# Attention: the next unit's keys and values loaded in eight pieces, one at each query block

## The edit

Each query block i of a unit now loads the i-th eighth of the next unit's K and V, after the divide of block i-1 and ahead of the block's moves of maxima. TensorE waits for the pieces as they are needed: piece j ahead of the maxima of the next unit's block j (j < 4), all eight at the start of a unit. A piece of K is six transfers of 32 KB and a piece of V one of 256 KB; a whole load was six of 256 KB and one of 2048 KB.

```diff
                 for r in range(GROUPS):
                     u, after, other = b * GROUPS + r, (b + 1) % IMAGES if r else b, 1 - r
-                    kv_due, summed_due = worked_out(sp, (u + KV_FIRST) * KV_COUNT), worked_out(sp, step(u, 0))
-                    sp.wait_ge(ones_loaded, ONES_COUNT)
-                    sp.wait_ge(kv_loaded, kv_due)
-                    sp.wait_ge(summed, summed_due)
-                    load_kv(after, other, 0, QBLOCKS)
                     for i in range(QBLOCKS):
                         n = block_of(u, i)
                         if i:
                             divide(b, r, i - 1, block_of(u, i - 1))
+                        kv_due, summed_due = worked_out(sp, (n + KV_FIRST) * KV_COUNT), worked_out(sp, step(u, STEPS[i]))
+                        sp.wait_ge(ones_loaded, ONES_COUNT)
+                        sp.wait_ge(kv_loaded, kv_due)
+                        sp.wait_ge(summed, summed_due)
+                        load_kv(after, other, i, i + 1)
                         for x in range(STEPS[i], STEPS[i + 1]):
                             for k, j in turned_in(x):
                                 move_maxima(target(u, k), j)
...
-                        if j == 0:
-                            pe.wait_ge(kv_loaded, (u + (KV_FIRST + 1)) * KV_COUNT)
+                        if j < AHEAD:
+                            pe.wait_ge(kv_loaded, (block_of(u, j) + (KV_FIRST + 1)) * KV_COUNT)
...
                     u = b * GROUPS + r
+                    pe.wait_ge(kv_loaded, (block_of(u, 0) + KV_FIRST) * KV_COUNT)
                     for x, (i, y) in enumerate(PLACES):
```

More of the change, by code:

```diff
@@ L1361, in _ @@
             sp.wait_ge(q_loaded, Q_COUNT * (UNITS * QBLOCKS + QBLOCKS))
-            sp.wait_ge(kv_loaded, KV_COUNT * (UNITS + KV_FIRST))
+            sp.wait_ge(kv_loaded, KV_COUNT * (UNITS * QBLOCKS + KV_FIRST))
         @block.tensor
```

## The program it belongs to

```python
B, T, C = Bt, Tt, Ct = t.shape            # 4 images, 4096 tokens, 128 channels
qkv = x @ w_attn
q, k, v = split and reshaped to 8 heads of 16
att = jnp.einsum('bqhd,bkhd->bhqk', q, k) / sqrt(16)
att = softmax(where(causal, att, -inf))
out = jnp.einsum('bhqk,bkhd->bqhd', att, v).reshape(Bt, Tt, Ct)
return out @ w_proj
```

## Baseline

| | |
|---|---|
| time, median of 3 runs | 8756.42 us (8751.63 to 8762.56) |
| the profiled execution | 8769.88 us, its span 8767.9 us |
| attention | from about 4.9 ms to 8.24 ms of the span |
| DMA share, 5000 to 8260 us | 0.11 |
| DMA share and granted clock, 5418 to 5437 us | 0.77 and 0.63 |
| granted clock, 5437 to 5460 us, and 5460 to 5800 us | 0.86 and 0.98 |
| whole load of V (2048 KB), issue to landing | 17.6 us, eight times |
| wait of the reciprocal for the sums, 5005 to 5060 us | 5.3 us, once |
| the same, 5418 to 5440 us | 18.1 us, once |
| the same, 5795 to 5850 us | 24.3 us in two waits, the longest 12.4 us |
| the same, 6200 to 6260 us | 17.9 us, once |

### One profiled run, no edit

How to read it: one execution, slowest core, us unless ns; L and a number is a source line. 1 busy time by engine, 2 the same in 40 slices (tenths; PEclk the granted TensorE clock), 3 DMA queues, 4 the chain that set the end, 5 groups by cost and what they waited for, 6 DMA issues and landing times. The chain is left out here.

```text
span 8767.9 us, 142458 instructions
## 1 busy us (share of the span) xinstructions
PE 6836.0 (78%) x41552; PEld 2540.4 (29%) x41584; DVE 7065.1 (81%) x6838; ACT 5092.2 (58%) x7567; POOL 3680.1 (42%) x1881
## 2 busy tenths in 40 slices
PE   7977777777777777777655498989898988889777
PEld 2322222222222222222222222222222222222344
DVE  2129999999999999999755687878787877878688
ACT  2335555555555555555444277767776767777522
POOL 0018888888888888888600000000000000000166
PEclk9989999999999999999877699999999999999999
DMA  3234444444444444444455301010101011110122
GB/s 102 73 138 162 165 168 167 168 166 159 166 169 169 167 166 161 166 168 165 163 189 191 103 19 32 16 36 13 38 12 36 12 39 20 30 33 18 34 67 68
DMA packets 381056, 906.54 MB, mean 103 GB/s; under 512 B 65594, under 2 KB 154554, under 8 KB 377802
## 3 DMA queue, kind: packets, MB, share of 16 engines
q1 hardware_dynamic: 380636, 900.85, 31.4%
HBM read 747.68 MB, written 152.99 MB: 103 GB/s over the span
## 5 line engine op out<-in xcount | busy, mean ns | idle before, releaser
L1554 DVE TENSOR_REDUCE at_top<-at_ring 128x2 f32<-128x1024 f32 (+2 forms) x2384 | 2608.1, 1129 | 460.1 <-PE at_ring L1374 237.3
L1499 ACT ACTIVATE at_weights<-at_ring,d 128x1024 f32<-128x1024 f32 (+3 forms) x2304 | 2340.7, 1041 | 824.8 <-PE at_ring L1397 461.2
L733 POOL TENSOR_TENSOR ss_drive<-ss_b_sb,ss_dx 128x1024 f32<-128x1024 f32 x1028 | 2409.3, 2356 | 409.5 <-DVE ss_h L827 364.7
L827 DVE TENSOR_TENSOR_SCAN ss_h<-ss_ps_decay,ss_carry,ss_drive 128x1024 f32<-128x1024 f32 x1025 | 2403.8, 2345 | 64.9 <-POOL ss_drive L733 60.2
L654 ACT ACTIVATE ss_ps_decay<-ss_delta,d 128x512 f32 (+1 forms) x2053 | 1399.5, 682 | 1378.8 <-DVE ss_h L827 1378.8
L539 PE MATMUL ss_ps_y<-ss_hc,c 128*128 128x512 f32 x4104 | 1993.0, 606 | 136.9 <-POOL ss_bc L782 136.9
L1547 POOL TENSOR_TENSOR at_o_out<-at_o_sb,at_inverse 128x512 f32<-128x512 f32 x64 | 81.3, 1271 | 3840.1 <-DMA at_inverse<-shares 3840.1
L1446 PE MATMUL at_ps_o<-at_weights,at_v_sb 128*32 128x256 f32 (+2 forms) x16896 | 1393.9, 402 | 14.1 <-ACT at_weights L1499 12.5
L836 DVE TENSOR_TENSOR ss_hc<-ss_h,ss_ps_c 128x1024 f32<-128x1024 f32 x1025 | 1251.5, 1221 | 89.1 <-PE ss_ps_c L529 51.2
L529 PE MATMUL ss_ps_c<-ss_bc,c 96*128 (+1 forms) x2052 | 636.2, 392 | 783.8 <-DVE ss_hc L836 763.0
L1384 PE MATMUL at_ring<-at_k_sb,at_q_sb 48*128 48x512 f16 (+3 forms) x4768 | 915.8, 382 | 275.1 <-ACT at_weights L1499 153.1
(11 more groups left out here) (195 smaller groups left out, 6208.9 us busy)
## 6 DMA issues: line engine op xcount, KB each, us to landing
ss_b_sb<-b_rows SPq DMA_DIRECT2D x1032, 512.0 KB, 3.7
cb_y<-scan_out SPq DMA_DIRECT2D x20, 2048.0 KB, 10.3
ss_x_in<-scan_in SPq DMA_DIRECT2D x66, 512.0 KB, 5.8
scan_in<-cf_dir SPq DMA_DIRECT2D x16, 2048.0 KB, 6.9
scan_out<-ss_y_sb SPq DMA_DIRECT2D x64, 512.0 KB, 5.8
ex_att<-attended SPq DMA_DIRECT2D x68, 256.0 KB, 2.8
values<-cb_v_sb SPq DMA_DIRECT2D x64, 256.0 KB, 2.2
at_v_sb<-values SPq DMA_DIRECT2D x8, 2048.0 KB, 17.6
```

The lines of the kernel that those rows point to most:

```text
L733: nc.gpsimd.tensor_tensor(drive[:, n % RING, :], b_sb[:, n % RING, :], dx[:, ds(half(q), STEP)], ALU.mult).then_inc(driven, 1)
L827: nc.vector.tensor_tensor_scan(h[:, n % 2, :], decay_of(n), drive[:, n % RING, :], initial=carry[:, ds(((q % SCAN_CHUNKS + SCAN_CHUNKS - 1 ...
L1499: nc.scalar.activation(weights[:, x % 2, p, :, off:BANK], ring[place][:, :].rearrange("p (e q) -> p e q", q=BANK)[:, :, off:BANK], ACT.Exp ...
L1554: nc.vector.reduce_max(top[:, :, p, t, kk], ring[slot][:, :].rearrange("p (e q) -> p e q", q=BANK)[:, :, 0:width], AX.X).then_inc(maxed, 1)
```

## Forecast, written ahead of the run

Attention's three compute engines run in step, so VectorE's wait for the softmax sums stops all. Savings of 44 us, 38 us and 8 us of clock sum to 90 us, little lost again: 8668 us, 8 times in 10 between 8635 and 8712.

## Timing with the edit

New time over old: 0.9898, so faster.

The changed kernel takes 8667.33 us (median of 4 runs, 8666.31 to 8676.74), against 8754.03 us for the kernel before (4 runs, 8751.63 to 8762.56): a ratio of 0.9898 with a 95% interval of 0.9885 to 0.991, 86.7 us less. The profiled execution took 8668.27 us, its span is 8666.2 us. (The profiled execution of before is 16 us above its median, so the two spans, 101.7 us apart, show somewhat more than the medians.)

What follows compares the result with a forecast made beforehand.

Steps and rivals of the forecast that it cites:

- Where the time is lost, in the reciprocal's wait for the sums: In attention, VectorE's reciprocal waits for the softmax sums, 165.3 us in 16 places, and stops all three compute engines.
- a burst into SBUF: Follow-up's rival: 3.5 MB in one burst slows the engines wherever it stands; load moved to block 4 takes 8740 to 8755 us.
- 11.1 us for each load: At each unit's first divide, a whole load costs 11.1 us; 44 us go in four places, 38 us in the other four.
- 7 us stay in four places: At the four loads with the 18 us wait, the store is still issued at 5421.42, so 7 us of each stay.
- 50 us stay at the ends of the images: About 50 us of the reciprocal's 165 us are waits at the end of the image loop and stay.
- Give-back of the clock, 8 us: After each shorter stop, the granted clock (0.63 in the wait, 0.86 just after, 0.98 later) gives back 1 us, 8 us total.
- 1 or 2 us of new wait in block 1: The pieces' issues, about 4 us of SyncE's time per later block, can make a new 1 or 2 us wait there.
- The loss of 224 us: Slower case: those 4 us of SyncE issuing become waits in all 56 later pieces, 8890 us; chance of slower 0.03.
- The reason is the queue: The small store of the sums, issued 5 us behind the 2 MB load of V, is delayed by the queue: 12.8 us.
- in proportion to bytes: Follow-up's rival for the load in halves: half the bytes ahead of the store keep half of the 87 us, 8710 us.

## Afterwards

### Why the prediction was right, and where steps of it failed

The main cause: the whole load of the next unit's K and V, 3.5 MB, was in flight near the start of each unit when SyncE issued the 8 KB store of the softmax sums of block 0 (the first divide of the unit), and the store was done only 12.8 us later (11.7 to 14.5 us over the eight units), in place of 1.7 us. VectorE stood at the reciprocal for those sums, and TensorE and ScalarE with it. With the load in eight pieces the store takes 1.7 us again, and the kernel 86.7 us less (8754.0 to 8667.3 us, ratio 0.9898 with an interval of 0.9885 to 0.991).

- **Where the time is lost, in the reciprocal's wait for the sums: right.** These waits were 165.3 us before and are 83.1 us after, and 82.4 us of that come off the first divide of the eight units. With the whole load moved, undivided, to block 4 the kernel took 8654.4 us (the kernel before took 8762.0 us in that group of runs), so neither the size of a transfer nor a burst into SBUF costs time by itself: there a small store was held up by 16.8 us as well, with nobody waiting for it.
- **11.1 us for each load: right.** A loop over the images holds two units. In the second units the wait at the first divide fell from a mean of 18.7 us to 8.0 us, 43.0 us for the four where 44 were forecast; in the first units from 39.5 us in all to 0.2 us, where 38 were forecast.
- **7 us stay in four places: right.** 6.6 to 9.0 us were left. With pieces but none in block 0, the four fell to 3.4 to 4.4 us and the kernel took 8652.9 us: about half of what stays is SyncE issuing the first piece ahead of the store. What the other half is, no run shows.
- **50 us stay at the ends of the images: right in kind.** The waits at the last divide of each image were 43.7 us and are 45.0 us. In one of them in the changed kernel (12.3 us) SyncE spent 6.1 us issuing six transfers of queries ahead of the store; no run moved these.
- **Give-back of the clock, 8 us: not there in half of the places, and open as a sum.** The forecast took 1 us a load from a shorter stop of TensorE. In the four second units, where a shorter stop is left, nothing came back: in the 23 us behind the reciprocal the granted clock, as a share of 2.4 GHz, was 0.84, 0.86, 0.86 and 0.84 before and is 0.83, 0.85, 0.85 and 0.83 now, and in one of them the matmul pair behind the stop took 0.50 us both after 17.6 us and after 6.0 us of idleness. In the four first units, where the stop is gone, the clock went from 0.85, 0.81, 0.71 and 0.85 to 0.85, 0.85, 0.85 and 1.00, and the way from the first reciprocal to the next from 92.8 to 88.5 us in all. The waits make 82 us of the 86.7; the other 4 to 5 us can't be placed, with runs of the two kernels up to 11 us apart. (In the profiled executions attention is 13 us shorter besides these waits, but that of the kernel before lies 16 us above its median.) So it is in part luck that the forecast of 8668 us lies within 1 us of the median.
- **1 or 2 us of new wait in block 1: not there.** The reciprocal's waits outside the first divides and the image ends went from 7.1 to 6.0 us. The seven further issues at a block fall into time that SyncE had. The loss of 224 us that they might have brought didn't come: pieces and whole load, both kept out of block 0, took 8652.9 and 8654.4 us.
- **"The reason is the queue": this step failed.** The prediction put the delay down to the store's place behind the load in SyncE's queue. With the whole load issued by ScalarE, on its own queue, a store issued behind it was still held until the load was down, 11.2 us from its issue, and the kernel took 8727.6 us, 29.7 us less than the kernel before in that group. What holds the store is that the load ahead of it is still in flight, whichever queue it came by. Size and place came out right all the same, because a load that is earlier, smaller or elsewhere is no longer in flight when the store comes; a second queue is not a way out. How the engines hold it, whether the bytes ahead delay its bytes or only its completion is reported late, no run here tells apart.
- **Not in proportion to bytes.** With half the load at block 0 and half at block 4 the kernel took 8668.6 us, as fast as with eight pieces; in the first image's second unit the store was 2.1 us late in place of 11.1. So a load costs by what of it is still in flight when the small transfer is issued, some 8 us behind the load's start here.

### What to carry to other kernels

A small transfer that an engine waits for in its program order should not be issued while a large one is in flight; look in the timeline for a store of a few KB whose follower starts many us later, and move the large load to a stretch where it lands before the next such round trip. Here splitting the load did that, and moving it whole to a longer block did it at least as well (107.5 us in place of 86.7, in two groups of runs whose intervals overlap), since no part of the load is then issued ahead of the first divide: the reciprocal's waits were 64.5 us in place of 83.1. Issuing the load from ScalarE didn't let the small store past it, and stopped ScalarE for up to 3.6 us each time.

### What the runs showed that was not expected

An 8 KB store on SyncE's queue, issued 7.7 us behind a 2 MB load on ScalarE's queue, took 11.2 us, up to the landing of the load; without a load in flight it takes 1.7 us. An 8 KB read issued 1.0 us behind such a load took 15.7 us, up to its landing too, in place of 1.6 us. And the DMA engines, 0.86 busy at 180 GB/s for 22 us into SBUF, took nothing measurable from TensorE (20.3 us busy of 22, clock 1.00) or VectorE (20.0 us): in the 22 us behind, with the DMA engines 0.05 busy, the two were busy for 19.9 and 20.4 us.
